# A new order of the chunk pipeline on every engine of a fused transformer and expert kernel

**Profiler page.** The page is one execution under the profiler, slowest core; times in us unless marked ns, Lnnn a source line. Parts: engine busy times, 40 slices in busy tenths (PEclk is TensorE's granted clock), DMA queues, the critical chain, the costliest instruction groups (busy, mean ns, idle before and its releaser), DMA issues.

```text
span 765.4 us, 16622 instructions
## 1 busy us (share of the span) xinstructions
PE 575.0 (75%) x5068; PEld 428.3 (56%) x5069; DVE 469.6 (61%) x1306; ACT 262.3 (34%) x548; POOL 274.6 (36%) x200
## 2 busy tenths in 40 slices
PE   3527678983889928889386981429999999999991
PEld 1415374571665725757275460327777787777770
DVE  5664784589774989644887017714656565655661
ACT  2205534513524235233331301003444444444440
POOL 0831728045157163183614111310333233323332
PEclk9559599996989979899787795559999999999997
DMA  8621373033273060742416770256223222222220
GB/s 290 233 79 62 123 247 133 2 111 110 74 267 135 14 205 0 260 152 62 160 41 203 287 271 3 85 194 230 47 40 46 42 43 41 44 43 34 48 41 1
DMA packets 41139, 86.20 MB, mean 113 GB/s; under 512 B 7318, under 2 KB 31791, under 8 KB 37007
## 3 DMA queue, kind: packets, MB, share of 16 engines
q1 hardware_dynamic: 22896, 65.13, 24.3%
q0 software_dynamic: 7200, 8.60, 6.6%
q10 hardware_dynamic: 11006, 12.01, 5.3%
HBM read 57.18 MB, written 29.44 MB: 113 GB/s over the span
## 4 chain that ended last, share of the span: by engine, by line
PE 54%; DVE 16%; issue 11%; DMA 9%; POOL 4%; ACT 3%; ACTq 1%; SPq 0%; POOLq 0%; DVEq 0%
PE bank L1728 7%; PE bank L1546 6%; PE bank L1717 4%; PE bank L1719 4%; PE bank L1718 4%; DMA out_x<-x_kept,ids 4%; PE bank L1729 3%; PE bank L1510 3%; PE bank L1445 3%; DMA stage<-in_moe_w 3%; PE bank L1526 2%; PE bank L1461 2%; PE bank L1555 2%; PE bank L1500 2%; DVE stats L944 2%
## 5 line engine op out<-in xcount | busy, mean ns | idle before, releaser
L1717 PE MATMUL bank<-xs_f,w_moe 128*128 128x128 f16 x624 | 124.0, 221 | 7.6 <-issue 6.2
L1719 PE MATMUL bank<-xs_f,w_moe 128*128 128x128 f16 x624 | 123.9, 221 | 0.0
L1718 PE MATMUL bank<-xs_f,w_moe 128*128 128x128 f16 x624 | 123.5, 221 | 0.0
L822 ACT ACTIVATE stage<-bank,cols 128x128 f32<-128x128 f32 x312 | 88.5, 375 | 95.9 <-PE bank L1719 83.0
L1717 PEld LDWEIGHTS bank<-xs_f,w_moe 128*128 x624 | 61.4, 98 | 43.6 <-issue 14.7
L622 POOL DMA_INDIRECT out_x<-x_kept,ids x39 | 62.2, 1594 | 65.6 <-DVE x_kept L1365 36.5
L1728 PE MATMUL bank<-w_moe,split 128*128 x208 | 78.7, 380 | 0.6
L562 POOL DMA_INDIRECT dispatched<-disp,slot x32 | 35.6, 1111 | 97.3 <-DVE disp L1155 60.8
L525 POOL TENSOR_TENSOR w_moe<-w_moe,sc_max 128x2048 f32<-128x2048 f32 x8 | 36.9, 4609 | 80.3 <-DVE sc_max L1024 80.3
L1445 PE MATMUL bank<-w_moe 128*128 128x512 f32 x64 | 36.3, 726 | 36.0 <-POOL w_moe L515 36.0
L1718 PEld LDWEIGHTS bank<-xs_f,w_moe 128*128 x624 | 61.6, 99 | 2.6
(11 more groups left out here) (242 smaller groups left out, 1264.2 us busy)
## 6 DMA issues: line engine op xcount, KB each, us to landing
stage<-in_moe_w SPq DMA_DIRECT2D x16, 1024.0 KB
w_split<-split SPq DMA_DIRECT2D x16, 1024.0 KB
w_moe<-w_split SPq DMA_DIRECT2D x8, 2048.0 KB, 8.2
w_moe<-in_bias SPq DMA_DIRECT2D x8, 1024.0 KB
xs<-dispatched ACTq DMA_DIRECT2D x41, 130.0 KB
w_moe<-in_x_f SPq DMA_DIRECT2D x4, 512.0 KB, 8.7
w_moe<-in_x_t SPq DMA_DIRECT2D x4, 512.0 KB
out_x<-x4b ACTq DMA_DIRECT2D x4, 512.0 KB
```

Source lines behind the costliest of these rows:

```text
L822: ins = act.activation(h32[j][:, f, :], bank[2 * j + g][:, P * (f % 4):P * (f % 4) + P], ACT.Relu, bias=moe_b1[:, bass.ds(e, 1), f], scale ...
L1717: pe.matmul(o, hi, xs_f[j][:, k, :], start=(k == 0), stop=False)
L1718: pe.matmul(o, hi, xs_f[j][:, KD + k, :], start=False, stop=False)
L1719: mm = pe.matmul(o, lo, xs_f[j][:, k, :], start=False, stop=(k == KD - 1))
```

**Old kernel.**

| | value |
|---|---|
| median of 3 runs | 771.55 us |
| span of the profiled execution | 765.4 us |
| TensorE matmul busy | 575.0 us (75%) |
| VectorE busy | 469.6 us (61%) |
| ScalarE busy | 262.3 us (34%) |
| GpSimd busy | 274.6 us (36%) |
| TensorE busy in 224 to 327 us (about one pass) | 81.00 of 103 us, granted clock 0.88 |
| VectorE busy in the same stretch | 78.58 us |
| start of the chunk passes, of the expert part | about 125 us, about 500 us |

**Computes.**

```python
# x: (32, 64, 256): 2048 tokens of width 256
# L0, adapter: down to 64, gelu, a 64x64 matrix chosen by the sequence's domain, up to 256, residual, layernorm
h = gelu(x @ down_W.T + down_b)
h = einsum('bsa,boa->bso', h, expert_W[domain]) + expert_b[domain] + domain_emb[domain]
x = layernorm(h @ up_W.T + up_b + x) * gamma + beta
# L1, attention (16 heads of 16, bias and mask) and feed-forward (1024)
x = _ln(x) * (1.0 + scale) + shift
probs = softmax(where(mask, -inf, q @ k.T / 4 + attention_bias))
x = x + (probs @ v @ Wo + bo)
x = x + gelu2((_ln(x) * g2 + beta2) @ W1 + b1) @ W2 + b2
# L2: pairs of elements are rotated by theta and phi
# L3: layernorm, norm over the sequence, style scale and shift, router, top 2 of 8 experts
x = x + sum over the two chosen experts of gate * (relu(h @ w1[e] + b1[e]) @ w2[e] + b2[e])
```

**Modification.** The loop over passes is written out in Python on every engine, and the order inside a pass is changed. On TensorE: the adapter's first two products (`down_projection`, `domain_experts`) go to the end of the pass before, the third one (`up_projection`) directly behind `turn2`; `turn1` of chunk c+2 goes ahead of `feed_forward2`; queries and keys come directly behind `feed_forward2`, ahead of `context` and `turn3`; `output_projection` goes ahead of `route`; `values` of chunk c+2 goes to the end of the pass. On VectorE: `scale_norm` of chunk c+2 goes ahead of the second scores, `rotate` ahead of the second weight split, `residual` and `norm2` of chunk c+1 into the pass. The scaled rows are written to `x1` in place of a tile shared with the queries. The PSUM banks of the adapter, of `turn1` and of the router change.

```diff
             # VectorE
-                norm2()
                 values()
-                if with_adapter:
-                    hidden, adapter_residual, norms = adapter(c + 2)
-                    scale_norm, *_ = attention(c + 2)
-                    hidden()
+                if c + 2 < NCH:
                     adapter_residual()
                     norms()
                 scores(0)
+                if c + 2 < NCH:
+                    scale_norm, *_ = attention(c + 2)
+                    scale_norm()
                 split_low(c + 1, 0)
                 scores(1)
                 sums(0)
+                rotate()
+                sums(1)
                 split_low(c + 1, 1)
-                rotate()
-                if with_adapter:
-                    scale_norm()
                 norm3()
-                sums(1)
                 style()
-                split_low(c + 1, 2)
+                stages = second_half(c + 1)
+                residual, norm2, *_ = stages
+                residual()
                 choose()
                 token_gates()
                 find_place()
                 copy_gates()
                 fill_rows()
+                split_low(c + 1, 2)
+                norm2()
+                accumulate()
+                if c + 3 < NCH:
+                    hidden, adapter_residual, norms = adapter(c + 3)
+                    hidden()
                 split_low(c + 1, 3)
-                residual, *_ = second_half(c + 1)
-                residual()
-                accumulate()
             # ScalarE
-                values(c + 1)
                 feed_forward_in(c)
-                if adapter:
-                    hidden(c + 2)
                 feed_forward(c, range(KF))
                 split_high(c + 1, 0)
                 exponentials(c + 1, 0)
                 split_high(c + 1, 1)
                 exponentials(c + 1, 1)
-                split_high(c + 1, 2)
-                if adapter:
+                if c + 2 < NCH:
                     queries(c + 2)
-                norm3(c)
-                if adapter:
                     keys(c + 2)
                 context(c + 1, 0)
+                norm3(c)
                 context(c + 1, 1)
+                split_high(c + 1, 2)
                 token_gates(c)
                 rows(c)
+                if c + 3 < NCH:
+                    hidden(c + 3)
+                if c + 2 < NCH:
+                    keep(c + 2)
+                    values(c + 2)
                 split_high(c + 1, 3)
-                if adapter:
-                    keep(c + 2)
                 store(c)
             # TensorE
+            down_projection(2)
+            values(1)
+            domain_experts(2)
+            for c in range(NCH - 1):
+                turn2(c)
+                if c + 2 < NCH:
+                    up_projection(c + 2)
+                feed_forward1(c, range(KF))
...
                 scores(c + 1, 0)
+                pe.wait_ge(ff_ready.sem, ff_ready.of(c, KF))
+                if c + 2 < NCH:
+                    turn1(c + 2)
                     pe.wait_ge(y_ready.sem, y_ready.of(c + 2, 2))
                 feed_forward2(c, range(0, 2))
                 scores(c + 1, 1)
                 feed_forward2(c, range(2, TT))
-                    turn1(c + 2)
                     queries(c + 2)
-                turn3(c)
                     keys(c + 2)
...
                 context(c + 1, 0)
+                turn3(c)
...
                 context(c + 1, 1)
+                output_projection(c + 1)
                 route(c)
+                if c + 3 < NCH:
+                    pe.wait_ge(x2_ready.sem, x2_ready.of(c + 1, 2))
+                    down_projection(c + 3)
                 rank(c)
                 turn_gates(c)
-                output_projection(c + 1)
+                if c + 2 < NCH:
+                    values(c + 2)
                 expert_biases(c)
+                if c + 3 < NCH:
+                    domain_experts(c + 3)
```

More of the change, by code:

```diff
@@ L58 @@
 DIGIT = E
+ADAPTER_BANKS = ((2, 3, 2), (2, 3, 2), (7, 6, 6), (7, 6, 6))
+TURN1_BANK = (0, 0, 4, 4)
 FIRST_HALF = 5
@@ L130, in build @@
         q_f = carve(P, KD, CT)
-        ada_t = q_f
         k_f = carve(P, KD, 2, CT)
@@ L394, in _, with load_features @@
                 sp.dma_start(dst[:], src).then_inc(early_in, 16)
-            def load_x(c):
+            def load_features(c):
                 sp.wait_ge(down_done.sem, down_done.of(c, 0))
@@ L399, in load_x, with load_experts @@
                              ).then_inc(x_f_in.sem, 16)
+            def load_experts(c):
                 sp.wait_ge(dom_ready, 1)
@@ L407, in load_x, with load_tokens @@
                                  ).then_inc(w_raw_in.sem, 16)
+            def load_tokens(c):
                 sp.wait_ge(y_ready.sem, y_ready.of(c, 0))
@@ L410, in load_x @@
                              ).then_inc(x_t_in.sem, 16)
+            def load_x(c):
+                load_features(c)
+                load_experts(c)
+                load_tokens(c)
             def load_bias(c):
@@ L432, in store_part @@
                              ).then_inc(w_out.sem, 16)
[L434 to L439, removed]
             load_x(0)
@@ L443, in _ @@
             load_x(1)
-            pass_parts(0)
-            with sp.Fori(0, NCH - 2) as c:
-                load_x(c + 2)
+            load_part(0, 0)
+            store_part(0, 0)
+            load_part(0, 1)
+            store_part(0, 1)
+            load_part(0, 2)
+            load_features(2)
+            load_experts(2)
+            store_part(0, 2)
+            load_part(0, 3)
+            load_tokens(2)
+            for c in range(NCH - 1):
                 load_bias(c + 1)
                 store_part(c, 3)
[L449 to L452, removed]
+                load_part(c + 1, 0)
+                if c + 3 < NCH:
+                    load_x(c + 3)
+                store_part(c + 1, 0)
+                load_part(c + 1, 1)
+                store_part(c + 1, 1)
+                load_part(c + 1, 2)
+                store_part(c + 1, 2)
+                load_part(c + 1, 3)
             store_part(NCH - 1, 3)
@@ L585, in _ @@
             pool.wait_ge(main_in, N_MAIN)
-            def beside(c, adapter):
-                if adapter:
-                    select(c + 2)
+            select(2)
+            for c in range(NCH - 1):
                 residual(c)
@@ L593, in beside @@
                 less_maximum(c + 1, 0)
+                if c + 2 < NCH:
+                    shift_norm(c + 2)
                 less_maximum(c + 1, 1)
+                probabilities(c + 1, 0)
                 rotate_odd(c)
-                if adapter:
-                    shift_norm(c + 2)
-                probabilities(c + 1, 0)
                 probabilities(c + 1, 1)
+                if c + 3 < NCH:
+                    select(c + 3)
                 dispatch(c)
-            with pool.Fori(0, NCH - 2) as c:
-                beside(c, True)
-            beside(NCH - 2, False)
             residual(NCH - 1)
@@ L642, in hidden @@
                 act.wait_ge(down_done.sem, down_done.of(c, 1))
-                act.activation(hid[:], bank[2][0:A, :], ACT.Gelu, bias=down_b[:, 0:1]).then_inc(hid_ready.sem, 1)
+                act.activation(hid[:], bank[ADAPTER_BANKS[c][0]][0:A, :], ACT.Gelu, bias=down_b[:, 0:1]).then_inc(hid_ready.sem, 1)
             def split_high(c, q):
@@ L768, in _ @@
             keep(1)
-            def beside(c, adapter):
-                values(c + 1)
+            hidden(2)
+            values(1)
+            for c in range(NCH - 1):
                 feed_forward_in(c)
-                if adapter:
-                    hidden(c + 2)
                 feed_forward(c, range(KF))
@@ L780, in beside @@
                 exponentials(c + 1, 1)
-                split_high(c + 1, 2)
-                if adapter:
+                if c + 2 < NCH:
                     queries(c + 2)
-                norm3(c)
-                if adapter:
                     keys(c + 2)
                 context(c + 1, 0)
+                norm3(c)
                 context(c + 1, 1)
+                split_high(c + 1, 2)
                 token_gates(c)
                 rows(c)
+                if c + 3 < NCH:
[3 more added lines that the diff above has]
+                    values(c + 2)
                 split_high(c + 1, 3)
-                if adapter:
-                    keep(c + 2)
                 store(c)
-            with act.Fori(0, NCH - 2) as c:
-                beside(c, True)
-            beside(NCH - 2, False)
             feed_forward_in(NCH - 1)
@@ L965, in hidden @@
                     dve.tensor_tensor(hid2[0:A, :].rearrange("p (b s) -> p b s", s=S),
-                                      bank[3][0:A, :].rearrange("p (b s) -> p b s", s=S),
+                                      bank[ADAPTER_BANKS[c][1]][0:A, :].rearrange("p (b s) -> p b s", s=S),
```

(96 more changed lines are left out.)

8 lines of the change are left out of this document (3 added, 5 removed).

**After the run.** The edit saved 1.4% of the run time.

The changed kernel takes 761.38 us (median of 4 runs, 760.8 to 762.13) against 772.44 us (4 runs, 769.63 to 774.74): a ratio of 0.9857, 95% interval 0.982 to 0.9894, or 11.1 us less. The forecast was 750 us.

A forecast was written before the change was run, and what follows sets the result against it. TensorE was taken to set the pace of the three middle passes, by waiting for VectorE's order. 771.5 - 18 (two passes) - 6 (last pass) + 2 (adapter start) = 749.5 us; predicted 750 us, range 732 to 767.

The forecast's parts named there:

- The reading that the forecast starts from: Middle passes: TensorE stands 13.48 us before the first query matmul, until VectorE's row scaling, whose input is ready by about 259.
- Queries and keys follow the second feed-forward at once, about 13.5 us less in each of two passes: Row scaling moved ahead of the second feed-forward: about 13.5 us less in each of two passes, net 9 us each.
- ScalarE's queue holds the fourth split ahead of the next feed-forward, 2 us more: Fourth weight part, loaded late in a pass: its split on ScalarE precedes the next feed-forward, 2 us more.
- 2 to 3 us of waiting for the third norm: Third norm still follows the rotation, its turn now between the two context halves: an estimated 2 to 3 us of waiting.
- The last pass gains 6 us: Last pass, no adapter: context half (5 us) partly fills the third norm's wait (at most 14.7 us); 6 us gained.
- The adapter start before the first pass costs 2 us, the expert part shifts whole: Before the first pass, starting the adapter costs about 2 us; the expert part behind the passes shifts whole.
- The way to a slower kernel that was named: Late weight loads stop both engines' queues, 7 to 8 us twice, plus late code: about 782 us; slower by over 1%: 0.09.
- 9 were expected: Net gain in each of two passes after the waits for the third norm and the fourth split: 9 us, 18 us together.

**Why the prediction was right in direction and too large.**

Forecast 750 us (a fall of 21.5 us), measured 761.38 against 772.44 us (a fall of 11.1 us, ratio 0.9857). Passes are counted from one turn (transposition by TensorE) of the second norm's output to the next. The measured outcome is this: the early queries took 13.8 and 9.9 us out of passes 0 and 1, the third norm's later turn put 6.6 and 3.5 us back, and the largest loss was the fourth weight split, which held up the next feed-forward on ScalarE. With that wait taken away, by putting VectorE's third split back ahead of the choice of experts, the kernel took 753.05 us, 8.3 us less. Behind it stood a second collision, GpSimd's mask beside the adapter's norms on VectorE, which cost little in the changed kernel as it was.

The reading that the forecast starts from was right in its size and wrong at two places. It said that TensorE stands for 13.5 us ahead of the first query product, released by VectorE's row scaling, whose input is ready at about 259. The trace of before names GpSimd's half of the scaling as the releaser. It stood behind GpSimd's part of the rotation and ended at 286.89, just ahead of the product at 286.94:

```profile
284.86 2.03 POOL L515 TENSOR_TENSOR w_moe<-w_moe,ada 128x512 f32<-128x512 f32 x2
```

And the scaling reads the adapter's output as turned by TensorE. That turn stood behind the second feed-forward and was done at 273.5, not at 259. The forecast of this step held all the same, because the change moves the turn and GpSimd's half forward as well as VectorE's. The steps one by one:

- **"Queries and keys follow the second feed-forward at once, about 13.5 us less in each of two passes": right in pass 0, too large in pass 1.** TensorE's time from the first scores to the first query product fell from 33.9 to 20.1 us and from 33.8 to 23.9 us; pass 1 has the wait for the adapter's norms in it (2.04 us). It is the order and not the loops written out: written out alone, with the old order, they gave 769.9 against 772.24 us.
- **"ScalarE's queue holds the fourth split ahead of the next feed-forward, 2 us more": the mechanism was right, and its size was the step that failed.** The first feed-forward's products waited 4.24, 6.17 and 5.84 us for ScalarE, in pass 1, pass 2 and chunk 3's second half, where the kernel before waited about 1 us. The stretch from the second norm's turn to the end of the first feed-forward was 8.5 us longer than before in pass 2 (granted clock 0.73 of full speed there, where before had 1.00) and 5.2 us longer for chunk 3. In pass 1 it was 7.1 us longer than in pass 0 of the same trace, where no split stood in the way; before is no measure there, as it did part of the adapter's work in this stretch. That is 20.8 us in three places, where 2 us in two were allowed. The forecast looked at where the fourth split stands and not at what starts its load. The third split was moved behind the routing, so the fourth load was issued 4.9 us ahead of the turn instead of 25.7 us, and takes 9.4 us. With the third split alone put back the waits fell from 16.2 to 2.8 us and the kernel took 753.05 us; with the fourth split deferred into the next pass instead, 754.22 us. These kernels won only 8.3 and 7.2 us, as in both of them pass 1 grew longer instead (100.5 and 99.6 us, not 97.2).
- **Not in the forecast: the adapter's norms fall on GpSimd's mask.** The change gives VectorE its norms at the start of pass 1, where GpSimd adds the mask. In the changed kernel four of the norm's 128x4 operations took 1.19 us each instead of 0.16, and TensorE waited 2.04 us for them behind the late feed-forward. With the third split put back the cost came out: 12.20 us for one such operation, 10.90 us of TensorE's waiting, and pass 1 at 100.5 us. With seven eighths of the mask left out as well the pass took 90.7 us and the kernel 740.62 us, 12.4 us less; the same cut in the old order gave 2.0 us, from the first chunk ahead of the passes, where both orders have this collision. What the mask costs the changed kernel itself was not measured.
- **"2 to 3 us of waiting for the third norm": too small.** The waits were 7.80 and 5.21 us in the two passes, and 0.68 and 1.11 us before. The rotation, two sums and a split stand ahead of the norm in VectorE's queue, and the rotation's first product took 3.28 us instead of 0.69 while GpSimd scaled probabilities. Moving the one split behind the norm gave 3.8 us (757.59 us).
- **"The last pass gains 6 us": it lost 7.4 us,** 87.3 to 94.7, of which 8.5 are the held feed-forward. Without it (third split put back) the pass took 87.4 us, no less than before. So the 6 us were not there either: the third norm's wait did fall, from 14.66 to 8.15 us, but TensorE now waited 3.55 us for GpSimd's scaled probabilities ahead of the context half that was to fill the time, and from the first scores to the end of the context only 1.7 us were won.
- **"The adapter start before the first pass costs 2 us, the expert part shifts whole":** the first turn came 0.5 us later, which decides nothing, since kernels with the same program up to there reach it at 131.19 to 133.63. The stretch from chunk 3's turn to the end was 3.9 us longer, from the held feed-forward; the expert part itself, from its first product, took 249.6 us against 250.8 and did shift whole.
- **The way to a slower kernel that was named** (both queues stopping behind late loads, 7 to 8 us in two passes, and code fetched late: 782 us) happened in part. Both queues did stop behind the fourth load in pass 1, ScalarE for 8.80 us and VectorE for 4.79, and TensorE lost 7.1 and 8.5 us in passes 1 and 2. No cost of the unrolled code was seen: alone it made the kernel 2.3 us faster. The kernel did not become slower, partly by luck of the forecast: pass 0, which starts with no split pending, gained 14.1 us where 9 were expected, 6.9 of them at its two ends, which the forecast had put at nothing.

The Trainium skill, "SBUF — State Buffer", section "SBUF: two separate sides", says that VectorE and GpSimd share a port pair under an exclusive lock held for the whole instruction; on VectorE's side it names operations in a two-port mode or with two SBUF inputs. The traces agree on the blocking (1.19 us for operations of 0.16 us beside mask operations of 1.26 us), and show it longer than one instruction: 12.20 us across nine back-to-back GpSimd operations.

**What to carry to other kernels.**

When work is moved in an in-order queue, follow each moved item to what it releases elsewhere (here a split that frees a buffer, and so the start of a load of 9.4 us), and look at who reads that load and what stands behind the reader. When work moves on one engine, look up what the engine beside it does at the new time: in these traces VectorE's small serial operations took 0.16 us while GpSimd was idle, and 1.19 us each, or 12.20 us for one, when it was not. A late piece hides the next one, so take collisions away one at a time and read the waits again.

**What was not expected of the hardware.**

- One VectorE operation on 128x4 elements took 12.20 us while GpSimd ran nine operations back to back, and 4.07 us when these were cut to 4.6 us. In the changed kernel four such operations took 1.19 us each beside the same mask. What decides when VectorE gets in is open. It is not only whether GpSimd's operations leave gaps: in the first chunk of the kernel before, eight mask operations ran in 9.80 us, as closely as the 9.83 us of the long block, and VectorE got through two operations in 1.32 and 1.19 us.
- GpSimd pays as well: one scaling of 128x2048 elements took 3.62 us beside one and 5.53 us beside another part of VectorE's work in the same pass, and one of the eight mask operations of pass 1 took 2.56 us where most took 1.26.
- After waits of 4 to 6 us ahead of the first feed-forward TensorE was at the lower of its two levels (1.2 instead of 2.4 GHz) for a part of what followed: its 32 products took 15.66 and 16.50 us (granted clock 0.89 and 0.85), and 13.90 us (1.00) without a wait. The length of the wait alone does not settle it: behind a wait of 1.67 us in pass 2 of the kernel with the third split put back they took 15.70 us, and behind one of 1.10 us in pass 2 of the kernel before, 14.00 us.
